# Gated cross-attention with an expert feed-forward: values centred by matmul, rows normalised on ScalarE, every queue in a new order

**Profiler page.** The page is one execution under the profiler, slowest core; times in us unless marked ns, Lnnn a source line. Parts: engine busy times, 40 slices in busy tenths (PEclk is TensorE's granted clock), DMA queues, the critical chain, the costliest instruction groups (busy, mean ns, idle before and its releaser), DMA issues.

```text
span 200.9 us, 4219 instructions; the slowest of 8 cores (198.1 to 200.9 us)
## 1 busy us (share of the span) xinstructions
PE 169.5 (84%) x1693; PEld 111.2 (55%) x1693; DVE 151.5 (75%) x302; ACT 103.6 (52%) x195; POOL 34.4 (17%) x51
## 2 busy tenths in 40 slices
PE   1975997617999777999897779999998999999992
PEld 0333575215666553658583537568664677667540
DVE  3677898898789299989999999997289415523772
ACT  2235397972038894777549726460635523533610
POOL 4303002213033000000023993404200000000000
PEclk9997899665899995799999969999999999999998
DMA  4599979700000014500240500000002000000002
GB/s 146 157 258 347 316 240 338 222 0 0 0 3 0 0 21 191 210 3 0 77 135 0 208 6 0 3 2 5 0 0 108 0 0 3 0 0 3 0 0 104
DMA packets 5331, 15.60 MB, mean 78 GB/s; under 512 B 1216, under 2 KB 1344, under 8 KB 5184
## 3 DMA queue, kind: packets, MB, share of 16 engines
q1 hardware_dynamic: 4736, 15.11, 22.8%
q10 hardware_dynamic: 576, 0.23, 0.5%
HBM read 14.29 MB, written 1.05 MB: 76 GB/s over the span
## 4 chain that ended last, share of the span: by engine, by line
PE 44%; DVE 32%; ACT 8%; issue 6%; DMA 6%; POOL 1%; ACTq 1%; DVEq 1%
PE y L1064 17%; PE hid L1064 17%; DMA tg<-in_gf 6%; PE u_lora L1064 6%; DVE w_l L879 6%; DVE C_l L655 3%; DVE hid L627 3%; DVE hid L622 3%; DVE gvs L637 2%; PE ring L1064 2%; ACT C_h L442 2%; DVE bn L704 2%; DVE gvs L640 2%; DVE x L696 1%; DVE x L691 1%
## 5 line engine op out<-in xcount | busy, mean ns | idle before, releaser
L1064 PE MATMUL y<-w_h,gvs 128*128 128x512 f16 x128 | 45.4, 402 | 1.0 <-DVE xoo L986 1.0
L1064 PE MATMUL u_lora<-a,gvs 128*128 128x128 f16 (+1 forms) x256 | 31.7, 211 | 6.6 <-DVE w_l L879 3.7
L386 ACT ACTIVATE hid<-hid,b1s 128x256 f32<-128x256 f32 x64 | 25.5, 474 | 20.9 <-PE hid L1064 19.8
L1064 PE MATMUL hid<-xT_h,w_h 128*128 128x256 f16 x128 | 34.9, 273 | 1.5 <-ACT hid L386 1.4
L1064 PE MATMUL hid<-xT_h,w_l 128*128 128x256 f16 x128 | 34.9, 273 | 0.0
L1064 PE MATMUL hid<-xT_l,w_h 128*128 128x256 f16 x128 | 34.9, 273 | 0.0
L1064 PEld LDWEIGHTS u_lora<-a,gvs 128*128 128x128 f16 x256 | 18.5, 100 | 18.9 <-issue 8.9
L622 DVE TENSOR_TENSOR hid<-hid,rb 128x512 f32<-128x512 f32 x16 | 10.9, 684 | 22.5 <-ACT hid L386 22.5
L1064 PE MATMUL y<-w_l,gvs 128*128 128x512 f16 x64 | 26.1, 408 | 0.0
L1064 PEld LDWEIGHTS y<-w_h,gvs 128*128 128x128 f16 x128 | 13.1, 102 | 14.6 <-issue 2.7
L1064 PE MATMUL u_lora<-identh 128*128 128x512 f16 x45 | 16.1, 508 | 4.1 <-DVE identb L901 4.1
(11 more groups left out here) (209 smaller groups left out, 348.9 us busy)
## 6 DMA issues: line engine op xcount, KB each, us to landing
stage<-in_w2t SPq DMA_DIRECT2D x4, 512.0 KB, 5.2
kvin<-in_ctx_T SPq DMA_DIRECT2D x2, 512.0 KB, 8.2
kvin<-in_ctx_tok SPq DMA_DIRECT2D x2, 512.0 KB, 9.2
hid<-in_w1t SPq DMA_DIRECT2D x2, 512.0 KB, 13.8
stage<-in_b1lo SPq DMA_DIRECT2D x1, 1024.0 KB, 11.9
gvs<-in_w1t SPq DMA_DIRECT2D x2, 512.0 KB, 10.1
kvin<-in_w1t SPq DMA_DIRECT2D x2, 512.0 KB, 4.2
kvin<-in_w2t SPq DMA_DIRECT2D x2, 512.0 KB, 5.3
```

What stands on the lines that cost most here:

```text
L386: act.activation(hid[:, int(second), i % 2, k * T:(k + 1) * T], H[i % 2][:, k * T:(k + 1) * T], ACT.Gelu_apprx_tanh, bias=b1s[:, 2 * i + k ...
L1064: return pe.matmul(out_, l, r, start=start, stop=stop, skip_group_check=True)
```

**Starting point.**

| | before |
|---|---|
| time, median of 3 runs | 202.82 us (lowest 202.56) |
| profiled execution: its own time | 202.61 us |
| profiled execution: span of the slowest core | 200.9 us |
| TensorE (PE) busy | 169.5 us (84%) |
| VectorE (DVE) busy | 151.5 us (75%) |
| ScalarE (ACT) busy | 103.6 us (52%) |
| GpSimd (POOL) busy | 34.4 us (17%) |
| DMA | 15.60 MB |

**Task.**

```python
# x, ctx: (32, 128, 512); 16 heads of 32; 8 experts of rank 8; hidden width 2048
def mlstm(q, k, v):                                 # q = layernorm(x), k = v = ctx
    ig, fg = [q, k, v] @ Wi + bi, [q, k, v] @ Wf + bf
    F = cumsum(log_sigmoid(fg)); log_D = F_s - F_t + ig_t (t <= s, else -inf)
    m = max_t log_D;  D = exp(log_D - m)
    C = (q @ k.T / sqrt(32)) * D
    h = C / (max(|sum C|, exp(-m)) + 1e-6) @ v
    return (h - mean(h)) * rsqrt(var(h) + 1e-6) * ln_scale          # per head
x = x + tanh(g_xattn) * mlstm(layernorm(x), ctx, ctx)
def ffn(x):
    p = softmax(x @ W_r.T + b_r);  w, e = top2(p)
    for each of the two: h = gelu(x @ W1.T + b1 + 2 * lora1[e](x))
                         y = h @ W2.T + b2 + 2 * lora2[e](h);  res += w * y
x = x + tanh(g_ffn) * ffn(layernorm(x))
```

**Patch.** The values are no longer loaded token by token: they are made from the turned context that already serves as keys. TensorE multiplies the split keys by a block matrix (the identity less 1/32 within each head), which gives the centred values in PSUM; ScalarE takes the high part from there and VectorE the rest. ScalarE's Identity activation, with the row's scale and bias, normalises the second pair's queries and the rows ahead of both feed-forwards; GpSimd works out the bias. For the second pair's queries and the first pair's feed-forward input, TensorE subtracts the high part in PSUM and ScalarE copies out the rest. Gate weights, gate biases and the two gate scalars come in one transfer instead of four. The loops that gave the order of TensorE, VectorE, ScalarE and the loads are written out as lists, with the pairs of operations (sum_v and sum_g, rest_v and rest_g, hi_v and hi_g, second_v, second_g and their low parts) as entries of their own and weight pieces between them.

```diff
-        ORDER = ["up0a", "a1", "up0b", "b1a", "up1a", "up1b", "b1b", "a2", "down0a", "down0b", "b2w", "up2a", "up2b",
+        ORDER = ["up0a", "a1", "b2w", "up0b", "a2", "b1a", "up1a", "b1b", "down0a", "up1b", "down0b", "up2a", "up2b",
                  "down1a", "down1b", "up3a", "up3b", "down2a", "down2b", "down3a", "down3b"]
...
         # loads (SyncE), order before and after
-            x0[0], x0[1], ctx_T[0], ctx_tok[0], x1, up0a, up0b, lnscale, ctx_T[1], small, b1w, br, b1c, ctx_tok[1],
-            up1a, up1b, down0a, down0b, up2a, up2b, b2, down1a, down1b, up3a, up3b, ...
+            tokens(1) tokens(0) keys(0) norm_scale() second_tokens() load("up0a") load("small") keys(1) load("up1a")
+            load("up0b") load("up1b") load("down0b") load("b1w") small_biases() load("down0a") keys_split()
+            load("up3a") second_bias() load("up2b") load("up3b") split("b1b") load("down1a") load("up2a") ...
...
         # GpSimd
             def rstd(n, which, b):
...
+                pool.wait_ge(rs.sem, rs.at(n, 3 * b + 2))
+                ts(rv[:, which, 2, b:b + 1], bn[:, which, b, 6:7], rv[:, which, 1, b:b + 1], -1.0, ALU.mult, ALU.mult)\
+                    .then_inc(rs.sem, 1)
...
         # ScalarE
-            act.dma_start(wg, wgate).then_inc(ld_wg.sem, 16)
-            act.dma_start(bg[:, :], bgate.partition_broadcast(P)).then_inc(ld_bg.sem, 16)
-            act.dma_start(tg[:, 0:1], gx.partition_broadcast(P)).then_inc(ld_t.sem, 16)
-            act.dma_start(tg[:, 1:2], gf.partition_broadcast(P)).then_inc(ld_t.sem, 16)
+                act.dma_start(gin, gates_in).then_inc(ld_g.sem, 16)
...
-                act.activation(vaug[0][:, :, :, 0:DH], vin.rearrange("p b (h e) -> p b h e", e=DH), ACT.Copy)\
-                    .then_inc(cp_v.sem, 1)
+                act.activation(vaug[0][:, b, :, 0:DH], heads(H[b][:, :]), ACT.Copy).then_inc(vc_h.sem, 1)
...
+            def query(n, b):
...
+                act.activation(qn[:, b, :], xin[:, n, b, :], ACT.Identity, bias=rv[:, 0, 2, b:b + 1],
+                               scale=rv[:, 0, 1, b:b + 1]).then_inc(q_nd.sem, 1)
+            def normed(m, b):
...
+                act.activation(uc[:, b, :], x1[:, b, :], ACT.Identity, bias=rv[:, 1, 2, b:b + 1],
+                               scale=rv[:, 1, 1, b:b + 1]).then_inc(xn_d.sem, 1)
+            def query_rest(n, b):
+                act.wait_ge(qt_r.sem, qt_r.at(n - 1, b + 1))
+                act.activation(qT[1][:, :, b, :], R[b][:, :].rearrange("p (c s) -> p c s", c=DC), ACT.Copy)\
+                    .then_inc(qt_l.sem, 1)
+            def x_rest(b):
+                act.wait_ge(xt_r.sem, xt_r.at(0, b + 1))
+                act.activation(xT[1][:, :, b * P:(b + 1) * P], R[b][:, :].rearrange("p (c s) -> p c s", c=DC),
+                               ACT.Copy).then_inc(xt_l.sem, 1)
...
         # VectorE
-            def value_sums(n):
-                dve.wait_ge(ld_v.sem, ld_v.at(n, 16))
-                dve.tensor_reduce(vsum[:, :], vin.rearrange("p b (h e) -> p (b h) e", e=DH), AX, ALU.add)\
-                    .then_inc(cp_v.sem, 1)
-            def values(n):
-                v3 = vin.rearrange("p b (h e) -> p (b h) e", e=DH)
-                dve.wait_ge(cp_v.sem, cp_v.at(n, 1))
-                stt(v3, vsum[:, :].unsqueeze(2).to_broadcast([P, HB, DH]), -1.0 / DH, v3, ALU.mult, ALU.add)\
-                    .then_inc(cp_v.sem, 1)
+            def value_low(n, b):
+                dve.wait_ge(vc_h.sem, vc_h.at(n, b + 1))
+                tt(vaug[1][:, b, :, 0:DH], heads(H[b][:, :]), vaug[0][:, b, :, 0:DH], ALU.subtract).then_inc(vc_l.sem, 1)
...
         # TensorE
+            def centred(n):
+                pe.wait_ge(cen_d.sem, 1)
+                for b in range(2):
+                    for c in range(DC):
+                        for a in range(2):
+                            last = mm(H[b][:, c * P:(c + 1) * P], kT[a][:, c, b * P:(b + 1) * P], centre[:, :],
+                                      start=(c == 0 and a == 0), stop=(c == DC - 1 and a == 1))
+                    last.then_inc(vc_p.sem, 1)
+            def without_high(bank, high, done):
+                mm(bank[:, :].rearrange("p (c s) -> p c s", c=DC), minus[:, :], high, False, True).then_inc(done.sem, 1)
```

More of the change, by code:

```diff
@@ L275, in _ @@
[L275 to L282, removed]
@@ L291, in _, with second_tokens @@
[L291 to L302, removed]
+            def second_tokens():
+                sp.dma_start(xin[:, 1, :, :].rearrange("p b d -> p (b d)"), x[1].rearrange("s b d -> s (b d)"))\
+                    .then_inc(ld_x[2].sem, 16)
@@ new lines, in _ @@
+            tokens(0)
+            keys(0)
+            norm_scale()
+            second_tokens()
+            load("up0a")
+            load("small")
+            keys(1)
+            load("up1a")
+            load("up0b")
+            load("up1b")
+            load("down0b")
+            load("b1w")
+            small_biases()
+            load("down0a")
+            keys_split()
+            load("up3a")
+            second_bias()
+            load("up2b")
+            load("up3b")
+            split("b1b")
@@ L305, in _ @@
+            load("down1a")
+            load("up2a")
+            load("down1b")
+            split("down1b")
+            load("down2a")
+            load("down2b")
+            split("up3b")
+            load("down3a")
+            load("down3b")
+            store_first()
+            store(0)
+            store(1)
             sp.wait_ge(st_o.sem, 16 * (NP + 1))
@@ L356, in _ @@
             rstd(0, 0, 1)
+            centring()
             rstd(1, 0, 0)
@@ L362, in _ @@
             rstd(0, 1, 1)
[L363 to L372, removed]
+            powers(0)
+            scaled_sums(1, 0)
+            head_rstd(1, 0)
+            scaled_sums(1, 1)
+            rstd(1, 1, 0)
+            head_rstd(1, 1)
+            rstd(1, 1, 1)
+            powers(1)
         @block.scalar
@@ L504, in _ @@
             softplus(0)
-            value_high(0)
             turned(0)
+            query(1, 0)
+            weights("up0a")
             decay_exp(0, 0)
@@ L535, in _ @@
+            weights("up0b")
+            weights("a2")
             head_rstd(0, 1)
-            weights("up0b", "b1a", "up1a", "up1b")
+            normed(0, 0)
             softplus(1)
+            value_high(1, 0)
+            weights("b1a")
+            weights("up1a")
+            turned(1)
             x_high(0, 0)
+            normed(0, 1)
+            value_high(1, 1)
             x_high(0, 1)
-            turned(1)
-            for r in range(8):
-                decay_exp(1, r)
+            x_rest(0)
@@ new lines, in _ @@
+            decay_exp(1, 1)
+            decay_exp(1, 2)
+            decay_exp(1, 3)
+            weights("b1b")
+            decay_exp(1, 4)
+            weights("down0a")
+            z_rows(0)
+            decay_exp(1, 5)
+            weights("up1b")
+            decay_exp(1, 6)
+            ratio_rows(0)
+            decay_exp(1, 7)
+            table("gelu_apprx_tanh_and_others")
+            gelu(0, 0, False)
+            weights("down0b")
+            gelu(0, 0, True)
+            c_high(1, 0)
@@ new lines, in _ @@
+            c_high(1, 1)
+            hi_v(0, 0)
+            gelu(0, 1, False)
+            c_high(1, 2)
+            c_high(1, 3)
+            hi_g(0, 0)
+            gelu(0, 1, True)
+            weights("up2a")
+            evacuate(1, 0)
+            hi_v(0, 1)
+            weights("up2b")
+            weights("down1a")
+            gelu(0, 2, False)
+            hi_g(0, 1)
+            gelu(0, 2, True)
+            evacuate(1, 1)
+            c_high(1, 4)
+            c_high(1, 5)
+            c_high(1, 6)
@@ new lines, in _ @@
+            squares(1, 0)
+            weights("down1b")
+            c_high(1, 7)
+            gelu(0, 3, False)
+            hi_v(0, 2)
+            hi_g(0, 2)
+            gelu(0, 3, True)
+            hi_v(0, 3)
+            weights("up3a")
+            gelu(0, 4, False)
+            evacuate(1, 2)
+            hi_g(0, 3)
+            weights("up3b")
+            gelu(0, 4, True)
+            evacuate(1, 3)
+            weights("down2a")
+            squares(1, 1)
+            gelu(0, 5, False)
@@ new lines, in _ @@
+            hi_v(0, 4)
+            gelu(0, 5, True)
+            hi_g(0, 4)
+            normed(1, 0)
+            gelu(0, 6, False)
+            weights("down2b")
+            hi_v(0, 5)
+            weights("down3a")
+            hi_g(0, 5)
+            x_high(1, 0)
+            gelu(0, 6, True)
+            normed(1, 1)
+            gelu(0, 7, False)
+            hi_v(0, 6)
+            x_high(1, 1)
+            gelu(0, 7, True)
+            weights("down3b")
+            hi_g(0, 6)
+            z_rows(1)
@@ new lines, in _ @@
+            hi_v(0, 7)
+            gelu(1, 0, False)
+            gelu(1, 0, True)
+            ratio_rows(1)
+            hi_g(0, 7)
+            hi_v(1, 0)
```

(337 more changed lines are left out.)

673 lines of the change are left out of this document (270 added, 403 removed).

**Predicted.** VectorE was taken as the limit before 130 us and TensorE from there to the end. 202.8 - 2.5 (start) - 2.5 (first attention) - 5 (70 to 130 us) = 192.8, plus 1 for waits: 194 us, range 187 to 202.

**After the run.** Faster: a run takes 10.1% less time than it did.

The kernel now takes 182.2 us (median of 4 runs, 181.2 to 183.9), against 202.8 us for the kernel before: a ratio of 0.899, 95% interval 0.894 to 0.904. The gain is 20.6 us, where the prediction had 9 and a range down to 187.

What follows compares the result with a forecast made beforehand.

Steps and rivals of the forecast that it cites:

- From 130 us on TensorE has no gap: From 130 us to the end TensorE is busy 10.00 of 10.00 us in one slice; the change removes none of its work.
- VectorE loses 10.7 us of work: Value sums and centring, four second normalisations, two query rests and their twins leave VectorE, together 10.7 us.
- One joint transfer gives 2.5 us at the start: At the start, one transfer replacing four small ones on ScalarE's queue, with less traffic beside it, gives back 2.5 us.
- the first attention gives 2.5: In the first pair's attention, two query rests and a value pass leave a mostly VectorE chain: 2.5 us.
- 2 us of offloads: From 70 to 130 us, the norms and a value pass leave VectorE: 2 us.
- 3 us of pieces moved ahead: From 70 to 130 us, weight pieces move ahead to where VectorE is idle: perhaps 3 us more.
- capped by TensorE's own work: From 70 to 130 us, TensorE's own work fills most of the stretch and limits the gain from moved weight pieces.
- 1 us back for new waits: Waits made by the new order cost 1 us, raising 192.8 to about 194 us.
- The other side: ScalarE's in-order queue, with ten added passes and earlier weight pieces, delays both other engines: about 206 us; chance of slower 0.1.

**Why the prediction was wrong.**

The main cause of the gain is the new order of the queues, in the overlap: the stretch between the first gelus of the two pairs, where the first pair's feed-forward runs beside the second pair's attention. It took 75.4 us before and 59.1 after, on core 0. That the order is the cause is shown twice. With VectorE's removed work put back into the new order (the values still made by TensorE) the stretch took 59.5 us; with the old order and the work moved off VectorE (the offloads) kept it took 76.5 us. In the whole time the two need each other: the new order without the offloads took 194.3 us, 8.5 less than before; the offloads gave the other 12 us, in the front (the stretch up to the first gelu), and in the old order they gained nothing.

- *From 130 us on TensorE has no gap, and the change takes nothing off it.* Right in the main: from the second pair's first gelu to the end it is 58.5 us before and 59.6 after. It is not without gaps, though: TensorE was idle for 5.6 us of it before and 4.1 after.
- *VectorE loses 10.7 us of work.* About right: putting the work back added 9.8 us to its busy time on core 0 (136.4 to 146.2).
- *One joint transfer gives 2.5 us at the start, and the first attention gives 2.5.* The sum came out near, the parts did not, so that is luck. The front is 7.3 us shorter on core 0, and 5.9 by the medians of the eight cores. The start gave nothing: VectorE's copy of the first pair's gate sums began at 17.6 us before and at 17.9 after on core 0 (medians of the eight cores 17.5 and 18.1). All of it came behind that, where VectorE is full: it was busy for 38.4 of the 40 us from 20 to 60 us. With its removed work put back it was busy for 38.6 of these 40 us, the front was 11.7 us longer than after (10.5 by the medians), and TensorE's mean clock in them was 0.84 against 1.00 on core 0.
- *From 70 to 130 us: 2 us of offloads and perhaps 3 us of pieces moved ahead to where VectorE is idle, capped by TensorE's own work.* This is the step that failed. The overlap gave 16.3 us. In the new order the offloads were worth 0.4 us there (59.5 to 59.1). Moving the pieces alone, in the old order, gave 1.4 us without the offloads and 3.0 with them, so their 3 us were about right for the stretch; but the place they moved to was not idle, and the front grew by 3.5 us. What was left out was the rest of the order. The cap was read too high. TensorE's busy time was taken for its work, and it isn't when the clock falls: in the kernel before, TensorE was busy for 3.5 of the 5 us from 75 us on, at a mean clock of 0.60, and for all of the next 5 at 0.72. From the first pair's first gelu to the end, with nearly as many matmuls on record (1153 and 1146), TensorE was busy for 119.8 us before and 114.4 after, and idle for 14.2 and 4.3. So of the 15.3 us gained there some 9.9 are idle time and 5.4 slower matmuls: a wait on TensorE cost both. TensorE caps the stretch now, at 59.1 us, of which it is busy for 58.9.
- *1 us back for new waits.* None are seen in the overlap: TensorE has 0.25 us of idle time in it.
- *The other side: ScalarE's queue, with the added passes, holds up the rest.* It didn't happen in the order that was made: ScalarE's share of the front rose from 33.9 of 67.0 us to 42.8 of 59.7, and the front was shorter all the same. Something like it may be seen in the old order, where the same passes made the front 3.5 us longer on core 0, but only 1 us by the medians of the eight cores.

The new order has a price in the front. Without the offloads its front is 4.4 us longer than before; the weight pieces that it moves there (b2w, a2, b1b, down0a: 4.9 us on VectorE) account for about that.

How an order can be worth 16 us with nearly the same work: before, each step went through sums on VectorE, high parts on ScalarE, rests on VectorE and then TensorE, and blocks of pieces and attention steps stood in VectorE's list in between. ScalarE waited 11.8 us in the overlap for the sum of v alone, after the change 1.9. TensorE waited 5.5 us for the rests of weight pieces, after the change no such wait shows. The Trainium skill says in "TensorE: Matmul & The Clock Gate" (section "Architectural detail: the array is 16× 32×32, not 1× 128×128") that the queues of ScalarE and VectorE are strictly first in, first out; by that rule a short step waits for whatever stands ahead of it. The trace agrees: with the pieces back in their old blocks, and nothing else moved but one step that depends on them, TensorE waited 12.6 us for pieces' rests and the overlap took 80.7 us. VectorE also has less to do in the stretch (55.9 us against 66.8): besides the 4.9 us of pieces, rests of values now stand ahead of it and the last rests behind it. That alone doesn't do it: in the old order with the offloads and the pieces moved, VectorE was idle for 12.6 of 73.5 us.

The order is a whole: the pieces moved alone in the old order gained 1.4 us in the overlap, and the pieces put back alone in the new one lost 21.6. Undoing the splitting of TensorE's second product, or of the pairs of sums, rests and high parts, cost 4.7 and 5.2 us, and both together 5.8. How the remaining 10 us divide between the pieces, the attention's steps and the order of the loads stays open.

**What to carry to other kernels.**

Where several engines hand short steps to each other in order, price a new order by the latency of one step through all of them, not by the work moved into idle time: a busy share of 90% on two engines (89% each in the overlap before) can be the result of each waiting for the other. Take TensorE's need in a stretch at its full clock before calling it a floor. A lighter engine pays only where the order lets it be the limit: here the same offloads gained 12 us in the new order and nothing in the old one.

**What the runs showed that was not expected.**

A row normalisation is dearer on ScalarE with a scale and a bias for each row: 806 ns for 128x512, against 537 ns on VectorE and 601 ns for a copy of the same size from PSUM on ScalarE. The offloads as a whole paid all the same: in the new order the time was 182.2 us with them and 194.3 without, and ScalarE, at 107.8 us of 178.4 on core 0, had the room.
